# Reloading a residual in four column pieces, and moving a stream of weight reads to later blocks

## The chip, the cores and the metric

The kernel runs on all 8 cores of one Trainium2 chip. Every core works on its own 1024 tokens and reads the same weights; there is no exchange between cores. The metric is the device time of the slowest core, in microseconds (us).

## The reference

Two layers follow each other, both on `x = x + f(layernorm(x))`. The weights of the first are brought to -1, 0, 1 with one scale for a whole matrix, so the mean of |w| over the whole matrix must be known before the first weight can be rounded. Cut to what matters here:

```python
def bitlinear(x, w):                 # act: 8 bit per token, w: -1, 0, 1 / scale
    return act_quant(x) @ weight_quant(w).T
def weight_quant(w):
    scale = 1.0 / maximum(mean(abs(w)), 1e-05)      # mean over the whole matrix
    return clip(round(w * scale), -1, 1) / scale

x1  = x + bitlinear(ctx, o_w)                       # after attention
hn  = rmsnorm(x1, ffn_norm_w)
gate, val = split(hn @ ffn_up_w.T)                  # 8192 columns: up stage
y   = x1 + bitlinear(silu(gate) * val, ffn_down_w)  # 4096 -> 2048: down stage
x   = x + y                                         # the residual
# second layer: gate/up with 16384 columns, projection back to 2048
```

In the kernel `x1 + x` is formed once, called x2 here, and stored to HBM; the down stage adds its product to it.

## The kernel before

**Stages.** T = 1024 tokens are 8 token tiles of 128 (`tc` 0 to 7), D = 2048. The program is one list of instructions for each engine, written out by hand; engines wait for each other by named semaphores. SyncE (SP) and GpSimd (POOL) only issue DMAs, each in the order of its list, so whatever stands behind a waiting step of a list waits too. ScalarE (ACT) and VectorE (DVE) run their lists in order as well.

**Up stage** (TensorE line 527). 32 blocks `j`, each with two weight tiles (gate and value) and two token halves `th`: 4 groups of 16 matmuls of 512 columns. The weight tiles come through a ring of four buffers `upw`, issued by POOL (line 334): tile n waits until both halves of tile n-4 have been multiplied. During blocks 2 to 9 the DVE adds x to y1 (`x2_add`), POOL stores the sum to `x2_hbm` (line 339, semaphores `x2_stA` for the first four stores, `x2_stB` for the other four) and loads the next x tile (line 326), all in the same POOL list as the weight tiles. In the same stage the mean of |ffn_down_w| is finished. It takes 32 units of 128x2048; 8 of them are summed in an earlier stage, the other 24 are read here: SP loads them into the ring `dring` of four buffers of 1 MB (line 281), after a wait for `x2_stA`, because the ring lies where the first four stored tiles were. ScalarE sums one by `mean_unit` (line 707) at the middle of a block, in the number that `while done < min(24, 3 * (j - 7) // 2)` sets (line 851): one and two units in turn from block 8 on, all 24 by block 23. The DVE takes the sum at block 24.

**Down stage** (TensorE lines 567 and 557 to 561 ahead of it). The product silu(gate)*val is scaled and rounded by the DVE (`sv_scaled`, `svq_out`, 32 steps, semaphore `svq_v`). The output has four column windows `w` of 512, each for 8 token tiles in 8 PSUM banks, each bank the sum over 32 steps in 8 weight groups `c`. Window 0 runs group by group over all tiles, following the rounding; windows 1 to 3 run tiles 0 to 3 and then 4 to 7. Weights: SP loads 1 MB tiles into two buffers `wfsd` (line 287), ScalarE rounds them (`dn_round`: line 860, then line 868 once the old weights of that group are free), the DVE clips them (`dn_clip`, line 986). The DVE empties a bank with `dn_add` (line 1321): `xo = bank * a_dn + xo`, where `xo1_t(tc)` holds the residual x2. Window w+1 of a tile may start on its bank only when `xo_add` says that window w of the tile was added. In the DVE's list the seven clips of window 1 (units 8 to 14) stand ahead of the eight adds of window 0.

**Residual.** `xo1_t(tc)` lies where the f32 product of rounding steps was, so POOL reloads x2 tile by tile from tile 7 down to tile 0 as those steps finish (line 347, one DMA of 1 MB for each tile of 2048 columns). `dn_add` waits for its tile's load (`tile_ld`) in window 0 alone. After window 3 POOL stores the tiles (line 350).

The functions that the change touches:

Of the kernel before, what the change touches and what calls it, by code (L numbers as in the profile page):

```python
# [18 lines left out]
NTC, KD = 8, 16  # L19
# [28 lines left out]
def build_program():  # L48
# [18 lines left out]
    x2_hbm = nc.dram_tensor("x2_hbm", [T, D], F32, kind="Internal").ap()  # L67
# [11 lines left out]
    def S(name):  # L79
        if name not in sems:  # L80
            sems[name] = st.enter_context(nc.semaphore(name))
        return sems[name]
# [71 lines left out]
    def y1_t(tc):  # L154
        return PV(32 + tc * 8, 128, D, F32)
# [40 lines left out]
    def xo1_t(tc):  # L196
        return PV(32 + tc * 8, 128, D, F32)
# [44 lines left out]
    def sync(e):  # L242
        consts = ((cosT.rearrange("p (c f) -> p c f", c=8), cos_in.rearrange("(c p) f -> p c f", p=128)),
                  (sinT.rearrange("p (c f) -> p c f", c=8), sin_in.rearrange("(c p) f -> p c f", p=128)),
                  (identb, idb_in), (identf, idf_in), (quad, quad_in),
                  (mask0, mask0_in), (mask1, mask1_in))
        for dst, src in consts:
            e.dma_start(out=dst, in_=src).then_inc(S("const_ld"), 16)
        for i in range(48):
            if i < 40:  # L250
                if i >= 4:
                    e.wait_ge(S("mean_abs"), i - 3)
                e.dma_start(out=mring[i % 4], in_=wq_u[8 + i]).then_inc(S("mean_ld%d" % (i % 4)), 16)
            else:
                e.dma_start(out=wfix[i - 40], in_=wq_u[i - 40]).then_inc(S("wfix_ld%d" % (i - 40)), 16)

        e.wait_ge(S("tr_cp"), 16)
        e.wait_ge(S("mean_abs"), 48)
        for n in range(8, 48):
            m = n - 8  # L260
            if m >= 3:
                e.wait_ge(S("qk_a"), n - 4)
            e.dma_start(out=qring[m % 3], in_=wq_u[n]).then_inc(S("qw_ld%d" % (m % 3)), 16)
        e.drain().then_inc(S("end_sp"), 1)

        fence_wait(e, 1)

        def load_wo(n):
            if n < 2:
                e.wait_ge(S("at_pv"), 8 * (n + 1))  # L270
            else:
                e.wait_ge(S("ow_a"), n - 1)
            e.dma_start(out=ost[n % 2], in_=wo_u[n]).then_inc(S("ow_ld%d" % (n % 2)), 16)

        for n in range(16):
            load_wo(n)
        e.wait_ge(S("x2_stA"), 64)
        for n in range(24):
            if n >= 4:
                e.wait_ge(S("mean_abs"), 64 + n - 3)  # L280
            e.dma_start(out=dring[n % 4], in_=wdn_u[8 + n]).then_inc(S("dm_ld%d" % (n % 4)), 16)
        for n in range(32):
            if n < 2:
                e.wait_ge(S("up_mm"), 124 + 4 * n)
            else:
                e.wait_ge(S("dn_a"), n - 1)
            e.dma_start(out=wfsd[n % 2], in_=wdn_u[n]).then_inc(S("dw_ld%d" % (n % 2)), 16)
        for n in range(NTU):
            if n < 2:
                e.wait_ge(S("dn_a"), 31 + n)  # L290
            else:
                e.wait_ge(S("tw_sgn"), n - 1)
            e.dma_start(out=stg[n % 2], in_=wgu_u[n] if n < NGU else wpr_u[n - NGU]).then_inc(
                S("tw_ld%d" % (n % 2)), 16)
        for i in range(2):
            e.wait_ge(S("out_st%d" % i), 16 * NJ // 2)


    def gpsimd(e):
        e.dma_start(out=anw_s, in_=anw_in).then_inc(S("anw_ld"), 16)  # L300
        for tc in range(NTC):
            b = tc % 2
            if tc >= 2:
                e.wait_ge(S("y_done"), tc - 1)
            e.dma_start(out=x_s[b], in_=x_in[tc * 128:(tc + 1) * 128, :]).then_inc(S("x_ld%d" % b), 16)
        e.wait_ge(S("mean_abs"), 48)
        for r in range(24):
            w, p = r // 3, r % 3
            if r >= 4:
                v, q = (r - 4) // 3, (r - 4) % 3  # L310
                if q < 2:
                    e.wait_ge(S("mean_abs"), 48 + 2 * v + q + 1)
                else:
                    e.wait_ge(S("dn_part"), v + 1)
            e.dma_start(out=mring[r % 4], in_=wo_u[2 * w + p] if p < 2 else wdn_u[w]).then_inc(
                S("om_ld%d" % (r % 4)), 16)
        e.wait_ge(S("at_s"), 16)
        for tc in range(NTC):
            e.dma_start(out=y1_t(tc), in_=x_in[tc * 128:(tc + 1) * 128, :]).then_inc(S("tile_ld%d" % tc), 16)
        e.wait_ge(S("at_pv"), 32)  # L320
        e.dma_start(out=fnw_s, in_=fnw_in).then_inc(S("fnw_ld"), 16)
        e.wait_ge(S("o_mm"), 16)

        def load_x(k):
            t = (k + 4) % 8
            e.dma_start(out=xrd2[k % 2], in_=x_in[t * 128:(t + 1) * 128, :]).then_inc(S("xr_ld%d" % (k % 2)), 16)

        for k in range(2):
            load_x(k)
        e.wait_ge(S("o_mm"), 24)  # L330
        for n in range(64):
            if n >= 4:
                e.wait_ge(S("up_mm"), max(up_pos((n - 4) // 2, n % 2, 0), up_pos((n - 4) // 2, n % 2, 1)) + 1)
            e.dma_start(out=upw[n % 4], in_=wup_u[n]).then_inc(S("up_ld%d" % (n % 4)), 16)
            if 9 <= n < 25 and n % 2:
                k = (n - 9) // 2
                t = (k + 4) % 8
                e.wait_ge(S("x2_done"), k + 1)
                e.dma_start(out=x2_hbm[t * 128:(t + 1) * 128, :], in_=y1_t(t)).then_inc(
                    S("x2_stA" if k < 4 else "x2_stB"), 16)  # L340
                if k + 2 < 8:
                    load_x(k + 2)
        e.wait_ge(S("x2_stA"), 64)
        e.wait_ge(S("x2_stB"), 64)
        for tc in range(NTC - 1, -1, -1):
            e.wait_ge(S("svq_v"), 32 - 2 * tc)
            e.dma_start(out=xo1_t(tc), in_=x2_hbm[tc * 128:(tc + 1) * 128, :]).then_inc(S("tile_ld%d" % tc), 16)
        for tc in range(NTC):
            e.wait_ge(S("xo_add"), 24 + tc + 1)
            e.dma_start(out=xo1_hbm[tc * 128:(tc + 1) * 128, :], in_=xo1_t(tc)).then_inc(  # L350
                S("xo1_st%d" % min(tc, 2)), 16)
        e.wait_ge(S("xo1_st0"), 16)
        e.wait_ge(S("xo1_st1"), 16)
        e.wait_ge(S("xo1_st2"), 16 * 6)
        e.wait_ge(S("gu_mm"), 2 * NGU)
        for j in range(2):
            load_xo1(e, j)
        for j in range(NJ):
            e.wait_ge(S("out_ev"), 2 * j + 2)
            e.dma_start(out=out_hbm[j * 128:(j + 1) * 128, :], in_=outsc[j % 2]).then_inc(S("out_st%d" % (j % 2)), 16)  # L360
            if j + 2 < NJ:
                e.wait_ge(S("xo1_tr"), j + 1)
                load_xo1(e, j + 2)
# [335 lines left out]
    def scalar(e):  # L699
# [9 lines left out]
        for i in range(48):  # L709
            if i < 40:  # L710
                e.wait_ge(S("mean_ld%d" % (i % 4)), 16 * (i // 4 + 1))
                mean_unit(i, mring[i % 4], sink_s)
                tc = i // 5
# [37 lines left out]
        for i in range(97):  # L751
            w, tc = i // NTC, i % NTC
            if 1 <= i <= 64:
                j = i - 1
# [3 lines left out]
                             in_=ptb[j % 2][:, 0:512].rearrange("p (h c) -> p h c", h=4), func=AF.Copy).then_inc(  # L758
                                 S("tr_cp"), 1)
            elif i > 64:  # L760
                j = i - 1
# [81 lines left out]
        done = 0  # L843
        for n, (j, th) in enumerate(up_order):
            e.wait_ge(S("up_mm"), up_pos(j, 0, th) + 1)
            if j:
                e.wait_ge(S("up_sv"), sv_pos(j - 1, th) + 1)
            e.activation(out=silu_s[th], in_=pm[(j % 2) * 4 + th][:], func=AF.Silu).then_inc(S("up_silu"), 1)  # L848
            if j and th:
                sv_abs(j - 1)  # L850
                while done < min(24, 3 * (j - 7) // 2):
                    e.wait_ge(S("dm_ld%d" % (done % 4)), 16 * (done // 4 + 1))
                    mean_unit(64 + done, dring[done % 4], dring[done % 4], 72 + done)
                    done += 1
# [119 lines left out]
    def vector(e):  # L974
# [116 lines left out]
        for i in range(96):  # L1091
            w, tc = i // NTC, i % NTC
# [222 lines left out]
        def dn_add(w, tcs):  # L1315
            for tc in tcs:
                xo = xo1_t(tc)[:, w * 512:(w + 1) * 512]
                e.wait_ge(S("dn_out"), w * NTC + tc + 1)
                if w == 0:
                    e.wait_ge(S("tile_ld%d" % tc), 32)  # L1320
                e.scalar_tensor_tensor(out=xo, in0=pm[tc][:], scalar=a_dn[:, tc:tc + 1], op0=ALU.mult, in1=xo,  # L1321
                                       op1=ALU.add).then_inc(S("xo_add"), 1)

# [240 lines left out]
```

## Time and profile before

| what | value |
|---|---|
| runs of the kernel | 3095.08, 3375.23 and 3526.86 us; the median is 3375.23 |
| profiled execution | 3097.34 us |
| its span, slowest core (core 0) | 3095.6 us |
| spans of the 8 cores | 3083.9 to 3095.6 us, granted TensorE clock 0.974 to 0.977 |
| TensorE matmuls busy | 2778.7 us, 90% of the span |
| VectorE, ScalarE busy | 1714.5 us (55%), 1686.4 us (54%) |
| up stage, TensorE line 527 | from 822.0 to 1280.5 us |
| down stage, TensorE line 567 | from 1304.8 to 1556 us |

The profile describes one execution, on its slowest core. Times in it count from the start of the span. What lies around the span is the difference between 3097.34 and 3095.6, 1.7 us.

### The profile page before, as it was taken

The page shows a single profiled execution, that of the slowest core. Times are in us where ns is not written, and L with a number is a line of the kernel's source. Part 1 is how long each engine was busy: PE and PEld are TensorE (multiplying, and loading weights), DVE is VectorE, ACT ScalarE, POOL GpSimd, SP SyncE. Part 2 cuts the span into 40 slices and gives each one's busy share as a digit, 9 for nine tenths or more (in the row PEclk, how much of TensorE's full clock was granted, in tenths as well). Part 3 has the DMA queues.
Part 4 walks back from the last instruction along what each step waited for, and adds up shares of the span by engine and source line. Part 5 has one row for each costly group of instructions (what it writes and reads, how often), then busy time and mean ns, then how long its engine had stood idle before and what let it go on. Part 6 is the DMA issues. An engine that isn't in the chain of part 4 may idle for free.

```text
span 3095.6 us, 43178 instructions; the slowest of 8 cores (3083.9 to 3095.6 us)
## 1 busy us (share of the span) xinstructions
PE 2778.7 (90%) x15814; PEld 1403.5 (45%) x15814; DVE 1714.5 (55%) x2382; ACT 1686.4 (54%) x1621; POOL 99.7 (3%) x174
## 2 busy tenths in 40 slices
PE   0149999669998999779989999999999999999999
PEld 0024444444443444334445555555555555555554
DVE  5757750576432111461556666666666666565555
ACT  5678886466412332454746666666666665444443
POOL 0000000000010000000000000000000000000000
PEclk9999999769999999889999999999999999999999
DMA  9977762028299884473533333333333334455452
GB/s 304 336 241 236 247 204 90 14 77 277 42 196 247 197 174 77 129 245 109 190 136 137 137 137 136 137 137 134 133 133 134 136 136 163 150 177 164 155 172 96
DMA packets 78175, 500.83 MB, mean 162 GB/s; under 512 B 9872, under 2 KB 11152, under 8 KB 23440
## 3 DMA queue, kind: packets, MB, share of 16 engines
q1 hardware_dynamic: 53488, 370.14, 35.0%
q0 software_dynamic: 24480, 127.94, 16.7%
q8 instruction: 129, 2.11, 0.3%
q14 instruction: 78, 0.64, 0.1%
HBM read 506.43 MB, written 25.17 MB: 172 GB/s over the span
## 4 chain that ended last, share of the span: by engine, by line
PE 84%; DMA 6%; DVE 5%; issue 3%; ACT 1%; SPq 0%; DVEq 0%; ACTq 0%; POOLq 0%
PE pm L636 28%; PE pm L691 14%; PE pm L527 13%; PE pm L408 11%; PE pm L588 6%; PE pm L567 5%; DMA arena<-wq_u 4%; PE pm L514 4%; DVE arena L989 2%; DMA arena<-wup_u 2%; DVE arena L992 1%; DMA arena<-x_hbm 1%; DVE arena L986 1%; PE pm L377 1%; PE pm L681 0%
## 5 line engine op out<-in xcount | busy, mean ns | idle before, releaser
L989 DVE TENSOR_TENSOR arena<-arena 128x2048 bf16<-128x2048 bf16 (+5 forms) x826 | 877.0, 1069 | 95.7 <-DVE arena L989 45.1
L636 PE MATMUL pm<-arena 128*128 128x512 bf16 x4096 | 909.2, 380 | 4.7 <-DVE arena L1361 2.1
L902 ACT ACTIVATE arena<-arena 128x2048 bf16<-128x2048 f32 x192 | 366.7, 1910 | 558.5 <-DVE arena L989 558.5
L636 PEld LDWEIGHTS pm<-arena 128*128 128x128 bf16 x4096 | 396.1, 98 | 461.1 <-issue 11.0
L527 PE MATMUL pm<-arena 128*128 128x512 bf16 x2048 | 447.1, 381 | 10.3 <-DMA arena<-wup_u 10.3
L691 PE MATMUL pm<-arena 128*128 128x512 bf16 x2048 | 452.5, 379 | 0.2 <-issue 0.2
L989 DVE TENSOR_TENSOR arena<-arena,pm 128x512 f32<-128x512 f32 (+1 forms) x350 | 221.6, 681 | 356.7 <-PE pm L527 352.0
L905 ACT ACTIVATE arena<-arena 128x2048 bf16<-128x2048 f32 x192 | 366.6, 1909 | 63.4 <-PE pm L636 37.2
L408 PE MATMUL pm<-arena 128*128 128x512 bf16 x1536 | 344.9, 381 | 10.1 <-DVE arena L986 10.1
L527 PEld LDWEIGHTS pm<-arena 128*128 128x128 bf16 x2048 | 201.0, 98 | 254.8 <-issue 17.0
L691 PEld LDWEIGHTS pm<-arena 128*128 128x128 bf16 x2048 | 198.4, 98 | 227.6 <-issue 0.9
L986 DVE TENSOR_SCALAR arena<-pm 128x128 bf16<-128x128 f32 (+1 forms) x195 | 56.5, 290 | 429.2 <-PE pm L588 423.4
L567 PE MATMUL pm<-arena 128*128 128x512 bf16 x1024 | 226.5, 383 | 27.7 <-DVE arena L1321 16.6
L986 DVE TENSOR_SCALAR arena<-arena 128x2048 bf16<-128x2048 bf16 (+4 forms) x202 | 148.4, 748 | 150.1 <-ACT arena L868 70.7
L408 PEld LDWEIGHTS pm<-arena 128*128 128x128 bf16 x1536 | 148.2, 98 | 177.8 <-issue 13.7
L848 ACT ACTIVATE arena<-pm 128x512 f32<-128x512 f32 x64 | 38.2, 597 | 327.9 <-PE pm L527 326.9
L588 PEld LDWEIGHTS pm<-arena 128*128 128x128 bf16 x3072 | 187.5, 98 | 45.3 <-issue 0.7
L588 PE MATMUL pm<-arena 128*128 128x128 bf16 x3072 | 202.9, 219 | 0.2 <-DVE arena L989 0.2
L707 ACT ACTIVATE arena<-arena 128x2048 bf16<-128x2048 f32 (+1 forms) x88 | 167.7, 1906 | 48.4 <-DMA arena<-wq_u 47.4
L377 PE MATMUL pm<-arena 128*128 128x128 bf16 x384 | 39.7, 249 | 158.3 <-DVE arena L985 158.3
L567 PEld LDWEIGHTS pm<-arena 128*128 128x128 bf16 x1024 | 100.6, 99 | 152.5 <-issue 36.1
L989 DVE TENSOR_TENSOR arena<-pm,arena 128x512 f32<-128x512 f32 x192 | 124.5, 685 | 75.3 <-PE pm L408 60.1
(118 smaller groups left out, 1698.9 us busy)
## 6 DMA issues: line engine op xcount, KB each, us to landing
arena<-wgu_u SPq DMA_DIRECT2D x128, 1024.0 KB, 4.8
arena<-wq_u SPq DMA_DIRECT2D x88, 1024.0 KB, 10.7
arena<-wpr_u SPq DMA_DIRECT2D x64, 1024.0 KB, 5.5
arena<-wdn_u SPq DMA_DIRECT2D x56, 1024.0 KB, 6.6
arena<-wup_u POOLq DMA_DIRECT2D x64, 512.0 KB, 6.8
arena<-x POOLq DMA_DIRECT2D x24, 1024.0 KB, 12.6
arena<-wo_u POOLq DMA_DIRECT2D x16, 1024.0 KB, 8.7
arena<-wo_u SPq DMA_DIRECT2D x16, 1024.0 KB, 7.0
```

The lines of the kernel that those rows point to most:

```text
L408: mm = e.matmul(pm[i % 4][:], actT[:, k, tc, :], wq2[w % 2][:, k * 512:(k + 1) * 512], start=k == 0, stop=k == KD - 1)
L514: mm = e.matmul(pm[obank[i % 4]][:], actT[:, k, tc, :], wo2[w][:, k * 512:(k + 1) * 512], start=k == 0, stop=k == KD - 1)
L527: mm = e.matmul(pm[(j % 2) * 4 + g * 2 + th][:], upw[n % 4][:, k * 128:(k + 1) * 128], actT[:, k, th * 4:th * 4 + 4, :].rearrange("p t c - ...
L567: mm = e.matmul(pm[tc][:], svT[:, 31 - p, tc, :], wqd[c][:, kk * 512:(kk + 1) * 512], start=p == 0, stop=p == DN_K - 1)
L588: mm = e.matmul(gs_bank(n)[:, 0:128], quad, kc(wab[n % 2])[:, k, :], start=k == 0, stop=k == KD - 1)
L636: mm = e.matmul(pm[o % 5][:], kc(wqg[u % 3])[:, k, :], zT[th][:, k, :, :].rearrange("p t c -> p (t c)"), start=k == 0, stop=k == KD - 1)
L691: mm = e.matmul(pm[o % 5][:], kc(wqg[n % 3])[:, kk, :], h2_t(q * 16 + kk)[:, th * 512:(th + 1) * 512], start=q == 0 and kk == 0, stop=q == ...
L707: e.activation(out=sink, in_=src, func=AF.Abs, accum_out=msum[:, col:col + 1]).then_inc(S("mean_abs"), 1)
L902: e.activation(out=wab[n % 2], in_=stg[n % 2], func=AF.Abs).then_inc(S("tw_abs"), 1)
L905: e.activation(out=dst, in_=stg[n % 2], func=AF.Sign).then_inc(S("tw_sgn"), 1)
L986: return e.tensor_scalar(out=out, in0=in0, scalar1=s1, scalar2=s2, op0=op0, op1=op1)
L989: return e.tensor_tensor(out=out, in0=a, in1=b, op=op)
```

## The change

Three things:

- The residual is reloaded in quarters of 512 columns (256 KB). The first quarter of each tile keeps the place and the waits of the whole tile's load. Quarter w of a tile (w = 1 to 3) is issued when the add of quarter w-1 of that tile has finished, that is one window before it is used. `dn_add` waits for its quarter in every window.
- SP's reads for the mean in the up stage wait for the second four stores of x2 (`x2_stB`) where they waited for the first four (`x2_stA`).
- ScalarE sums two units a block, from block 12 to block 23, where it summed one and two in turn from block 8 to block 23.

```diff
@@ def sync(e)
-        e.wait_ge(S("x2_stA"), 64)
+        e.wait_ge(S("x2_stB"), 64)
         for n in range(24):
...
@@ def gpsimd(e)
         e.wait_ge(S("x2_stA"), 64)
         e.wait_ge(S("x2_stB"), 64)
+
+        def load_x2(tc, w):
+            e.dma_start(out=xo1_t(tc)[:, w * 512:(w + 1) * 512],
+                        in_=x2_hbm[tc * 128:(tc + 1) * 128, w * 512:(w + 1) * 512]).then_inc(S("tile_ld%d" % tc), 16)
+
         for tc in range(NTC - 1, -1, -1):
             e.wait_ge(S("svq_v"), 32 - 2 * tc)
-            e.dma_start(out=xo1_t(tc), in_=x2_hbm[tc * 128:(tc + 1) * 128, :]).then_inc(S("tile_ld%d" % tc), 16)
+            load_x2(tc, 0)
+        for w in range(1, 4):
+            for tc in range(NTC):
+                e.wait_ge(S("xo_add"), 8 * (w - 1) + tc + 1)
+                load_x2(tc, w)
...
@@ def scalar(e)
-                while done < min(24, 3 * (j - 7) // 2):
+                while done < min(24, 2 * (j - 11)):
...
@@ def vector(e), dn_add
                 e.wait_ge(S("dn_out"), w * NTC + tc + 1)
-                if w == 0:
-                    e.wait_ge(S("tile_ld%d" % tc), 32)
+                e.wait_ge(S("tile_ld%d" % tc), 16 * (w + 2))
```

## Rows read from the trace of the kernel before

**Rows 1.** Spans and mean granted clock of the slowest and the fastest core.
```profile
core 0: 3095.6 us, clock 0.974
...
core 2: 3083.9 us, clock 0.976
```

**Rows 2.** Timeline of TensorE, up stage: start, us, instructions, count, idle before and its releaser.
```profile
830.67 117.58 PE L527 MATMUL pm<-arena 128*128 128x512 bf16 x544
955.48 30.48 PE L527 MATMUL pm<-arena 128*128 128x512 bf16 x128 [7.23 <-DMA arena<-wup_u]
988.98 51.29 PE L527 MATMUL pm<-arena 128*128 128x512 bf16 x230 [3.02 <-DMA arena<-wup_u]
```

**Rows 3.** Timeline of POOL, up stage: the DMAs that it issues.
```profile
975.70 0.54 POOL L339 DMA_DIRECT2D x_hbm<-arena  x1 [2.49 <-DVE arena L989]
979.60 0.53 POOL L334 DMA_DIRECT2D arena<-wup_u  x1 [3.35 <-PE pm L527]
...
997.91 0.53 POOL L334 DMA_DIRECT2D arena<-wup_u  x1 [10.88 <-PE pm L527]
```

**Rows 4.** Timeline of SP from 850 us on: when the reads for the mean begin.
```profile
919.69 83.75 SPq L281 DMA_DIRECT2D arena<-wdn_u  x10
```

**Rows 5.** Three stretches of a block: busy PE, PEld, DVE, ACT, POOL; clock, DMA share, GB/s.
```profile
882.70:896.50 13.80, 13.80 (x66) 6.23 (x65) 4.70 (x5) 2.14 (x3) 2.12 (x4) 1.00 1.00 227
951.80:965.80 14.00, 10.32 (x36) 4.17 (x37) 0.57 (x1) 1.01 (x2) 0.55 (x2) 0.67 1.00 261
1108.60:1122.40 13.80, 13.80 (x66) 6.22 (x65) 2.51 (x3) 6.02 (x8) 1.04 (x3) 1.00 0.89 210
```

**Rows 6.** DMA queues from 1060 to 1140 us: packets, MB, share of 16 engines.
```profile
q0 software_dynamic: 1672, 6.13, 48.1%
q1 hardware_dynamic: 1240, 8.98, 37.7%
...
arena<-wup_u POOLq DMA_DIRECT2D x12, 512.0 KB, 6.3
```

**Rows 7.** Single issues of a weight tile, at 900.4, 941.9 and 1060.2: us to landing last.
```profile
arena<-wup_u POOLq DMA_DIRECT2D x1, 512.0 KB, 11.7
...
arena<-wup_u POOLq DMA_DIRECT2D x1, 512.0 KB, 29.1
...
arena<-wup_u POOLq DMA_DIRECT2D x1, 512.0 KB, 10.4
```

**Rows 8.** Timeline of TensorE, down stage, window 0 and the start of window 1.
```profile
1342.56 7.07 PE L567 MATMUL pm<-arena 128*128 128x512 bf16 x32 [0.48 <-DVE arena L986]
1350.11 13.97 PE L567 MATMUL pm<-arena 128*128 128x512 bf16 x64 [0.49 <-DVE arena L986]
1380.70 19.58 PE L567 MATMUL pm<-arena 128*128 128x512 bf16 x82 [16.61 <-DVE arena L1321]
```

**Rows 9.** The chain that ended last, down stage: start us, us, what.
```profile
1356.32 23.39 DMA arena<-x_hbm
1380.70 150.38 PE pm L567 x688
```

**Rows 10.** Timeline of DVE, from the end of the rounding to the first adds.
```profile
1357.89 3.70 DVE L986 TENSOR_SCALAR arena<-arena 128x2048 bf16<-128x2048 bf16 x6 [0.54 <-DVE arena L985]
1368.82 0.69 DVE L986 TENSOR_SCALAR arena<-arena 128x2048 bf16<-128x2048 bf16 x1 [7.22 <-ACT arena L868]
1379.80 5.36 DVE L1321 SCALAR_TENSOR_TENSOR arena<-pm,arena 128x512 f32<-128x512 f32 x8 [10.29 <-DMA arena<-x_hbm]
```

**Rows 11.** Timeline of ACT: the first step of weight unit 14.
```profile
1364.47 2.09 ACT L860 ACTIVATE arena<-arena 128x2048 f32<-128x2048 f32 x1 [5.27 <-DMA arena<-wdn_u]
```

**Rows 12.** Single DMA issues in the down stage, at 1331.9 (both) and at 1332 to 1338.
```profile
arena<-wdn_u SPq DMA_DIRECT2D x1, 1024.0 KB, 6.6
arena<-x_hbm POOLq DMA_DIRECT2D x1, 1024.0 KB, 9.7
...
arena<-wdn_u SPq DMA_DIRECT2D x1, 1024.0 KB, 12.8
```

**Rows 13.** Timeline of TensorE on core 2: where window 1 starts there.
```profile
1369.72 55.56 PE L567 MATMUL pm<-arena 128*128 128x512 bf16 x238 [15.13 <-DVE arena L1321]
```

## The prediction

> **What bounds the kernel now.** I read the spans of the cores first, then the page, then the timeline of TensorE, then the timelines of the engines that it waits for. The eight cores lie within 12 us of each other at one granted clock, and core 0 is the slowest [rows 1], so one core can be read for all. The page's table of busy time gives TensorE 90% of the span: what can be won is time in which it stands still or runs slowly, and the two stages that the change touches have one such place each.
>
> In the up stage a run of 544 matmuls takes 117.58 us, 0.2161 us each, so a block of 64 takes 13.83 us [rows 2]. Then the engine stands for 7.23 us, until a weight tile lands. The 128 matmuls behind the stall take 30.48 us where 128 at 0.2161 would take 27.66: 2.82 us more. The granted clock over that stall and what follows it is 0.67, a mean between the chip's two levels of 2.4 and 1.2 GHz; it was 1.00 before TensorE stood still [rows 5]. A second stall shows 3.02 us of idle [rows 2]; with the slow matmuls behind it, it is best read from the POOL list, whose issues follow TensorE at a fixed distance: 997.91 less 979.60 is 18.31 us where a block takes 13.83, so 4.48 us [rows 3].
>
> Why did those tiles come late? SP's reads for the mean begin at 919.69 [rows 4], while stores of x2 and loads of x still run. Already before that, a block with a store, a load of x and two weight tiles keeps the 16 DMA engines at a share of 1.00 [rows 5], yet a weight tile lands after 11.7 us there [rows 7]. With the mean's reads on top it takes 29.1 us [rows 7]. What it may take follows from the ring: tile n is issued when tile n-4 is done, a block and a half before its first use, 1.5 times 13.83 or 20.7 us. 11.7 is under it, 29.1 above.
>
> In the down stage window 0 ends on TensorE at 1350.11 + 13.97 = 1364.08, and window 1 starts at 1380.70 after 16.61 us idle, released by the DVE's line 1321 [rows 8]. The DVE waited 10.29 us for the residual [rows 10], and the chain names that wait: the load of tile 0, issued at 1356.32, lands 23.39 us later [rows 9]. One step more hides behind it: the add stands behind the clip of unit 14, done only at 1369.51 because ScalarE's unit 14 started at 1364.47, after 5.27 us of waiting for its weights [rows 10, 11]. Those loads land after 12.8 us, once eight residual loads of 1 MB share the engines, and after 6.6 us when the first of them has only just been issued [rows 12]. The 688 matmuls behind the stall take 150.38 us against 688 times 0.2161 or 148.68: 1.70 us of slow clock [rows 9].
>
> **The change, part by part.**
>
> *Mean reads later (up stage).* SP now waits for the last store. It is issued at 975.70 [rows 3], on a time axis that holds the first stall of 7.23 + 2.82 = 10.05 us, so at 965.6 without it. With 8 to 12 us to land, about the 9.7 of the transfer of the same size in rows 12, the reads begin at about 975, when no store and no load of x is left. Blocks 2 to 9 are then like the block from 882.7 to 896.5 throughout: share 1.00, landing 11.7, no stall [rows 5, 7]. That removes 10.05 + 4.48 = 14.53 us. Its bounds: nothing won, if stores and x loads alone end in a backlog; all 14.53 otherwise. I take all of it, since 11.7 is 9 us from the 20.7 that matter. The first unit is summed in the middle of block 12. The run that starts at 830.67 begins in the middle of block 0 (32 of its 64 matmuls are done), so that is 12 times 13.83 later, near 997 [rows 2], over 20 us after the reads begin: ScalarE isn't held up, nor is the silu behind the unit, for which TensorE waits.
>
> *Two units a block, blocks 12 to 23.* The work on ScalarE is the same 24 units; a block with two of them shows it busy 6.02 us of 13.80 [rows 5]: hidden. DMA is what it costs. From 1060 to 1140 there are 80/13.83 = 5.78 blocks, thus 11.57 weight tiles and 8.98/1.049 = 8.56 reads for the mean. Queue 0 takes 48.1% of 80 us for the first, 3.33 us each, queue 1 37.7% for the second, 3.52 us each [rows 6]. Two and two are 13.70 us of 13.83 a block. That is nearly full, but the block with two units has 0.89 [rows 5], and a weight tile lands after 10.4 us in such a stretch [rows 7], half of the 20.7 allowed. The reads have even more time, two blocks. Cost: 0, and if the cover were gone, a stall like the second one, 4.48 us, for each block. All 24 are summed by block 23 as before, so what waits for the mean at block 24 isn't moved.
>
> *Residual in quarters.* Before window 1 it moves 2 MB where it moved 8. By rows 12 the weight loads then land like the first, in 6.6 us. Unit 14: its load is issued when ScalarE has written unit 12, and that waits for group 4 of window 0, done just before 1342.56 [rows 8]; +2 us for the write gives 1344.6, +6.6 gives 1351.2. Its last step waits for group 6 of window 0, in the middle of the row that starts at 1350.11: 1357.1. So it ends near 1359.1, and its clip runs right behind the six clips that end at 1361.59 [rows 10], at 1362.2. The residual's quarter of tile 0 is issued at 1356.32 as before. No row shows a 256 KB residual load. The nearest are the 1 MB one that lands in 9.7 us and the weight tile's 6.3 [rows 6, 12]; I take 6, or 1362.3. The first add then ends at 1363.1, before TensorE is done with window 0 at 1364.08, and the next seven follow at 0.67 us each (5.36 for eight [rows 10]) against 0.86 us for a tile's four matmuls. The stall goes with its slow clock: 16.61 + 1.70 = 18.31 us. Bounds: with 9.7 us the quarter lands at 1366.0, the add ends at 1366.8 and 2.7 us of idle stay; if the clip of unit 14 stays at 1369.51 as well, TensorE starts at 1370.4, 6.3 us stay, and I would give 1.7 for slow clock: 10.3 won. What is late next: nothing inside window 1, as its weights 8 to 13 are clipped by 1361.6.
>
> *Quarters 1 to 3 and their waits.* 24 further DMAs stand in POOL's list ahead of the stores of line 350; POOL has nothing else there. 0.53 us each as for the weight tiles [rows 3], so eight take 4.3 us. Those of window 1 are out by about 1370, and the first is needed at the middle of window 1, 128 matmuls or 27.7 us after 1364.08. Even a landing of 23.39 us [rows 9] would hide. Behind the DVE's new wait stand the clips for the next window, and TensorE needs both only 27.7 us later still. The last quarters leave at the end of window 2, a window before the stores. Cost: 0; a late one costs nothing until it is later than that.
>
> **The sum** against the profiled execution: 3097.34 - 14.53 - 18.31 = 3064.5 us, 1.1% less. Other cores have the same stalls (core 2 stands for 15.13 us at the same place [rows 13]), and core 0 starts as the slowest, so I keep its sum: 3064. The profiled time is 2.3 us above the lowest of the three runs and 278 below their median of 3375.23; the forecast is for an execution like the profiled one.
>
> **The rivals.**
>
> *The quarter of tile 0 is held up on its way out.* It is issued while the DVE runs its densest stretch, steps of 0.62 us back to back until 1361.59, then the clip of unit 14 [rows 10]. If the DMA starts only behind them, at 1362.2, and lands 3 to 6 us later, TensorE stands 2 to 5 us longer: 3067 to 3070. For it: the tile 0 load is slow, 23.39 us. Against: so are others when the engines are shared by eight of them, and the first issue of the stage lands in 9.7 us with the DVE as busy. 13%. The Trainium skill has this rule in SBUF — State Buffer, SBUF: two separate sides: GpSimd writes the descriptors of its DMAs through a port that VectorE holds in its fast two-port modes. By that rule more and smaller DMAs from GpSimd beside a busy VectorE are the wrong way; issuing them from SP would be its answer.
>
> *Only the down stage is relieved.* Stores and loads of x are at a share of 1.00 on their own [rows 5], so tiles could drift past 20.7 us by block 9. It speaks against this that 11.7 is far below, and that x loads end two blocks earlier than the stores. Then 18.31 are won: 3079. 9%.
>
> *Only the up stage is relieved*, because unit 14 or the quarter stays late: 3097.34 - 14.53 - 0 to 10.3, so 3073 to 3083. 5%. *The change does neither*, as the backlog is the chip's and not the order's: 3097. 3%.
>
> *Slower than before.* Two units a block and two weight tiles need more DMA time than a block has. Decides: more than 13.83 us for four transfers, by rows 6 it is 13.70. Each of the twelve blocks would then stall like the second one, 12 times 4.48 = 54 us, less the 32.8 won: 3118. Against it: the first 20.7 - 10.4 or 10 us of backlog are hidden, so the excess must be well over 1 us a block. 4%. In the Trainium skill, DMA: Bandwidth & Descriptors, Queues, rings and completion order, each DMA engine takes its queues in turn, packet by packet; by that rule the weight tiles, alone in queue 0 from block 10 on, would get their half whatever SP has queued. No run here shows it.
>
> **How the numbers follow.** The forecast, both stalls gone within 1.5 us, has 66%: 3064, with 3 us less or 5 more by which core ends last, and the 0.3% or 9 us by which executions differ. With the held-up quarter and the two half cases 93% are named. The range runs from 3055 (forecast less 9) to 3083, the top of the half cases, and leaves out 3097, 3118 and what the differences push over its ends. A measurement of this kernel tells about 2% from no change. 2% is 62 us, and the two stalls together are 33, so faster by over 2% has only the 2% for something unseen; slower by over 2% needs twice the stalls of the slow rival: 2%; within 2%: 96%.
>
> **What would show it.** In the up stage of the changed kernel TensorE has no idle that ends in a wup_u DMA, the block pitch is 13.83 from 830 to the end, and SP's first mean read starts near 975. In blocks 12 to 23 the share is 0.9 to 1.0 and tiles land in under 20 us. In the down stage window 1 follows window 0 with under 1.5 us idle; the first add starts near 1362 less the 14.5 won before, that is near 1348; the waits of the DVE name no x_hbm. The prediction is wrong if the clip of unit 14 still waits for wdn_u, if the quarter of tile 0 takes over 8 us, or if a wup_u wait appears in blocks 2 to 9 or 12 to 23.

## The result and the profile after

| | before | after |
|---|---|---|
| median of the runs | 3095.88 us (five runs) | 3065.64 us (four runs) |
| profiled execution | 3097.34 us | 3068.68 us |
| spans of the 8 cores in it | 3083.9 to 3095.6 us | 3055.4 to 3067.0 us |

The ratio is 0.9904 with a 95% interval of 0.9892 to 0.9917: faster by about 30 us, clear of noise and well under 2%. Single runs of 3200 to 3500 us, in which the cores of one die run at a lower clock, occur with both kernels; medians, ratios and intervals here leave them out. The forecast was 3064 us, 1.1% less, in a range of 3055 to 3083.

The spans first. Core 0, the slowest before [rows 1], has lost 36.4 us; the slowest core is now core 6, at 3067.0, and it was at 3085.6 before. From the slowest core to the slowest it is 28.6 us.

```profile
core 0: 3059.2 us, clock 0.980
...
core 6: 3067.0 us, clock 0.977
```

TensorE in the up stage, core 0 (start, us, instructions), and SP's reads for the mean. The whole stretch up to the small matmul of the mean is one row with no idle in it, where [rows 2] had two stops; 352.40/1632 is 0.2159 us a matmul, so the slow clock is gone with them. The reads begin at 971.89, after the last store, and no longer at 919.69 [rows 4].

```profile
830.30 352.40 PE L536 MATMUL pm<-arena 128*128 128x512 bf16 x1632
```
```profile
971.89 154.73 SPq L281 DMA_DIRECT2D arena<-wdn_u  x24
```

What that does to the DMA engines: two stretches of a block on core 6 (columns as in [rows 5]; the DMA share stands before the last number), one with a store, a load of x and two weight tiles but no read, one with two units. Both are full, at full clock; on the other cores the first has a DMA share of 0.89 to 1.01 and the second of 0.98 to 1.02. Below them the queues of core 0 from 1020 to 1103 us. Against [rows 6] queue 1 has gone from 37.7% to 48.6%, and a weight tile takes 8.8 us, not 6.3. That is the price of two units a block, and the 20.7 us of cover hide it.

```profile
923.80:937.60 13.80, 13.80 (x66) 6.26 (x65) 4.70 (x5) 2.13 (x4) 2.11 (x5) 1.00 1.04 225
1020.60:1034.40 13.80, 13.80 (x66) 6.27 (x64) 2.51 (x3) 6.02 (x8) 1.06 (x2) 1.00 1.03 230
```
```profile
q0 software_dynamic: 1728, 6.29, 49.3%
q1 hardware_dynamic: 1731, 12.61, 48.6%
...
arena<-wdn_u SPq DMA_DIRECT2D x12, 1024.0 KB, 9.1
arena<-wup_u POOLq DMA_DIRECT2D x12, 512.0 KB, 8.8
```

The down stage on core 0: TensorE's row now runs through the end of window 0 and into window 1, where [rows 8] had 16.61 us of idle. On VectorE the clip of unit 14 is now the seventh of one group without a gap, where it waited 7.22 us for ScalarE [rows 10], and the adds follow 0.26 us behind it.

```profile
1334.81 90.38 PE L576 MATMUL pm<-arena 128*128 128x512 bf16 x418 [0.49 <-DVE arena L995]
```
```profile
1342.57 4.30 DVE L995 TENSOR_SCALAR arena<-arena 128x2048 bf16<-128x2048 bf16 x7 [0.52 <-DVE arena L994]
1347.14 5.36 DVE L1329 SCALAR_TENSOR_TENSOR arena<-pm,arena 128x512 f32<-128x512 f32 x8 [0.26 <-DMA arena<-x_hbm]
```

Core 6 is the one core of eight that still stands there: TensorE waits 2.62 us, as its adds waited 2.38 us for the quarter of tile 0, which landed after 9.4 us and not 6.0. The last row is that quarter's issue.

```profile
1351.21 74.15 PE L576 MATMUL pm<-arena 128*128 128x512 bf16 x335 [2.62 <-DVE arena L1329]
```
```profile
1347.24 0.69 DVE L995 TENSOR_SCALAR arena<-arena 128x2048 bf16<-128x2048 bf16 x1 [1.16 <-ACT arena L877]
1350.32 5.36 DVE L1329 SCALAR_TENSOR_TENSOR arena<-pm,arena 128x512 f32<-128x512 f32 x8 [2.38 <-DMA arena<-x_hbm]
```
```profile
arena<-x_hbm POOLq DMA_DIRECT2D x1, 256.0 KB, 9.4
```

A ledger of all cores shows where 28 us went. Each column is the time from the first start of one group of instructions to that of the next: up-stage matmuls (line 527, after: 536), the small transposes behind them (557, 566), the first add of window 0 (1321, 1329), the first matmul of the second layer (636, 645), the last matmul of that same line.

```text
                     up stage   to first add   windows 1 to 3   second layer
core 0   before       463.5        94.3            176.5          1017.9
         after        448.7        76.8            175.4          1015.3
core 6   before       459.4        92.6            176.5          1018.0
         after        448.7        80.2            176.4          1018.9
mean of 8, before     459.5        93.2            177.0          1016.5
         after        448.7        76.9            175.7          1016.8
```

Core 0 won 14.8 us in the up stage and 18.6 in the down stage (17.5 and 1.1), as its own rows promised (14.53 and 18.31). The mean core won 10.8 and 17.6: its stalls were shorter. After the change every core takes 448.5 to 448.8 us for the up stage, so a core could only win as much as it had stood. Another 2.6 us of core 0's 36.4 come from the second layer, where the change does nothing.

### The profile page after: what moved, and what is told of

The parts are those of the page before. It is cut to its first block, busy times and chain, and to the rows that moved or that the text cites. A ratio compares the mean times of both kernels' runs of the same rounds, so it can differ in the third digit from the quotient of the medians.

```text
span 3067.0 us, 43250 instructions; the slowest of 8 cores (3055.4 to 3067.0 us)
## 1 busy us (share of the span) xinstructions
PE 2775.1 (90%) x15814; PEld 1403.1 (46%) x15814; DVE 1715.1 (56%) x2382; ACT 1686.6 (55%) x1621; POOL 113.9 (4%) x198
## 4 chain that ended last, share of the span: by engine, by line
PE 86%; DVE 5%; DMA 5%; issue 3%; ACT 1%; SPq 0%; DVEq 0%; ACTq 0%; POOLq 0%
PE pm L645 29%; PE pm L536 14%; PE pm L700 14%; PE pm L417 11%; PE pm L597 6%; PE pm L576 5%; DMA arena<-wq_u 4%; PE pm L523 4%; DVE arena L998 2%; DVE arena L1001 1%; DVE arena L995 1%; PE pm L386 0%; PE pm L690 0%; PE pm L478 0%; ACT arena L716 0%
## 5 line engine op out<-in xcount | busy, mean ns | idle before, releaser
L417 PE MATMUL pm<-arena 128*128 128x512 bf16 x1536 | 344.7, 381 | 10.1 <-DVE arena L995 10.1
L576 PE MATMUL pm<-arena 128*128 128x512 bf16 x1024 | 226.7, 384 | 13.4 <-DVE arena L995 10.8
L716 ACT ACTIVATE arena<-arena 128x2048 bf16<-128x2048 f32 (+1 forms) x88 | 167.8, 1906 | 50.2 <-DMA arena<-wq_u 48.6
```

What stands on the lines that cost most here:

```text
L417: mm = e.matmul(pm[i % 4][:], actT[:, k, tc, :], wq2[w % 2][:, k * 512:(k + 1) * 512], start=k == 0, stop=k == KD - 1)
L576: mm = e.matmul(pm[tc][:], svT[:, 31 - p, tc, :], wqd[c][:, kk * 512:(kk + 1) * 512], start=p == 0, stop=p == DN_K - 1)
L716: e.activation(out=sink, in_=src, func=AF.Abs, accum_out=msum[:, col:col + 1]).then_inc(S("mean_abs"), 1)
```

## The experiments

All run in rounds with the kernel before on the same chip; times are set against it by ratio. Lines of code are those of the changed kernel unless said.

### Either half alone

The residual in quarters, with the up stage as before:

```diff
-        e.wait_ge(S("x2_stB"), 64)
+        e.wait_ge(S("x2_stA"), 64)
...
-                while done < min(24, 2 * (j - 11)):
+                while done < min(24, 3 * (j - 7) // 2):
```

> The residual in quarters, with the up stage as it was before. Theory (two separate stalls, each with its slow clock): the stall ahead of window 1 goes, 18.3 us, and the up stage keeps its stall of 14.5 us on weight tiles, so 3096 - 18 = 3078 us, ratio 0.994. Rival (the stalls hang together, or a later handover eats one of them): under 12 us won here and more than 18 in the other half.

Ratio 0.9951 (0.9935 to 0.9966), 15 us less. TensorE on core 0: the stops for weight tiles are back, three on this core, and window 1 starts without one (core 2 stands there for 2.31 us, three others for under 0.5).

```profile
943.05 15.62 PE L536 MATMUL pm<-arena 128*128 128x512 bf16 x64 [2.26 <-DMA arena<-wup_u]
959.16 13.97 PE L536 MATMUL pm<-arena 128*128 128x512 bf16 x64 [0.49 <-DMA arena<-wup_u]
975.90 209.05 PE L536 MATMUL pm<-arena 128*128 128x512 bf16 x960 [2.77 <-DMA arena<-wup_u]
...
1337.25 83.04 PE L576 MATMUL pm<-arena 128*128 128x512 bf16 x384 [0.49 <-DVE arena L995]
```

The later reads and two units a block, with the residual in whole tiles:

```diff
@@ on the kernel before
-        e.wait_ge(S("x2_stA"), 64)
+        e.wait_ge(S("x2_stB"), 64)
...
-                while done < min(24, 3 * (j - 7) // 2):
+                while done < min(24, 2 * (j - 11)):
```

> The later mean reads and the two units a block, with the residual loaded as whole tiles. Theory: 14.5 us less, 3081.5 us, ratio 0.995; no idle of TensorE in the up stage, and 15 to 17 us idle ahead of window 1 with the clip of unit 14 again late. Rival (not additive): less than 8 us won.

Ratio 0.9964 (0.9950 to 0.9979), 11 us less. The mirror image (rows of core 0, TensorE, then VectorE): no stop in the up stage; ahead of window 1 13.94 us of idle (13.6 to 16.1 over the eight cores), the clip of unit 14 late by 4.19 and the adds waiting 10.66 us for the residual.

```profile
825.53 352.40 PE L527 MATMUL pm<-arena 128*128 128x512 bf16 x1632
...
1357.91 62.30 PE L567 MATMUL pm<-arena 128*128 128x512 bf16 x280 [13.94 <-DVE arena L1321]
```
```profile
1345.65 0.69 DVE L986 TENSOR_SCALAR arena<-arena 128x2048 bf16<-128x2048 bf16 x1 [4.19 <-ACT arena L868]
1357.01 5.36 DVE L1321 SCALAR_TENSOR_TENSOR arena<-pm,arena 128x512 f32<-128x512 f32 x8 [10.66 <-DMA arena<-x_hbm]
```

15 and 11 make 26, and the whole change gives 28 to 30: the halves are separate and add up within the intervals. Each is some 3 us below what core 0's rows gave. In the up stage the ledger has such a difference between core 0 and the mean core (14.8 against 10.8 us); in the down stage it has only 1.0 us of it (18.6 against 17.6), and the rest lies within the intervals, which reach from 10 to 20 us and from 6 to 15.

### What in the up stage does the harm

Only the gate goes back; two units a block from block 12 stay:

```diff
-        e.wait_ge(S("x2_stB"), 64)
+        e.wait_ge(S("x2_stA"), 64)
```

> The changed kernel with the reads for the mean let go after the first four stores again (x2_stA), two units a block from block 12 kept. SP then issues four reads of 1 MB near 920 and stops until block 12. Theory (stores, x loads and weight tiles alone fill the DMA engines, so whatever comes on top stays as backlog until the x traffic ends): 4 times 3.5 or 14 us of DMA time on top, weight tiles land after 11.7 + 14 = 26 us where 20.7 are allowed, TensorE stalls once for 3 to 7 us in blocks 8 to 9 plus up to 3 of slow clock, and the kernel takes 5 to 9 us more than the changed one. Rival (only the steady stream of one and two units a block does harm, a burst of four is absorbed): no stall and the time of the changed kernel within 2 us.

Ratio 0.9927 (0.9912 to 0.9943), against 0.9909 and 0.9904 for the changed kernel: 5 to 7 us are lost, though the intervals overlap. The profile is clearer. Every core has a stop for a weight tile (2.5 to 5.6 us), the slowest weight tile lands after 22.6 to 25.5 us where the changed kernel has 12.5 to 14.3, and the up stage takes 455.0 us in the mean, 6.3 more. Core 0, TensorE and SP:

```profile
947.87 152.44 PE L536 MATMUL pm<-arena 128*128 128x512 bf16 x694 [5.57 <-DMA arena<-wup_u]
```
```profile
914.32 185.22 SPq L281 DMA_DIRECT2D arena<-wdn_u  x19
```

So four reads, 4 MB once, thrown onto engines that are already full, stop TensorE 28 us later (942.3 less 914.3). The theory holds, with its size; the rival falls. By subtraction, the steady stream that came after them in the kernel before adds the rest, 10.8 - 6.3 = 4.5 us in the mean. The gate could not be tried alone with the old pace: ScalarE would wait in block 8 for reads that wait for a store of block 9, whose sum needs ScalarE. The two edits of the up stage belong together for that reason.

The rival on the other side, more DMA time a block than a block has, was priced at 4.48 us a block in the prediction, 54 us for twelve blocks. Three units a block in blocks 16 to 23 make it real:

```diff
-                while done < min(24, 2 * (j - 11)):
+                while done < min(24, 3 * (j - 15)):
```

> The changed kernel with three mean units a block, in blocks 16 to 23. Two weight tiles and three reads are 2 x 3.33 + 3 x 3.52 = 17.2 us of DMA time in a block of 13.83, 3.4 us too much, for eight blocks. Theory (backlog adds up, and is hidden only as far as the weight tiles' 20.7 us allow, 10 us over what they take now): 27 us of backlog, of which the ring of four reads keeps SP from queueing more than 4 MB, so weight tiles land after 15 to 20 us, ScalarE waits for reads, and TensorE stalls for 0 to 17 us in all, 3066 to 3083 us. Rival (weight tiles, alone in their queue, get their half of the DMA engines whatever SP has queued): weight tiles stay under 15 us, no stall for a weight tile; what is late is the reads, which ScalarE waits for, and TensorE stalls only if that wait exceeds a block, time within 2 us of the changed kernel or more only through ScalarE.

Ratio 0.9906 (0.9884 to 0.9927), the changed kernel's time. Core 0 from 1060 to 1170 us: the engines are full, split 50.5 to 49.2 between the queues; a read takes 19.6 us but a weight tile 11.4 (13.0 to 13.5 at most on all cores), and it is ScalarE that waits, 38.6 us in all (31 to 40 on the other cores). TensorE doesn't stop in the up stage, on any core.

```profile
q1 hardware_dynamic: 2595, 18.83, 50.5%
q0 software_dynamic: 2412, 8.77, 49.2%
...
arena<-wdn_u SPq DMA_DIRECT2D x17, 1024.0 KB, 19.6
arena<-wup_u POOLq DMA_DIRECT2D x16, 512.0 KB, 11.4
```
```profile
ACT arena L716 <- DMA arena<-wdn_u: 38.6, 14, 4.3
```
```profile
825.12 352.19 PE L536 MATMUL pm<-arena 128*128 128x512 bf16 x1599
```

The rival expectation holds and the theory doesn't: weight tiles that are alone in their queue, and need less than half of the engines' time, aren't late when the other queue is overfull. The near-even split proves little by itself: 16 weight tiles at 3.33 us are 48% of these 110 us anyway, so queue 0 got what it needed and queue 1 the rest. The Trainium skill has each DMA engine take its queues in turn, packet by packet (DMA: Bandwidth & Descriptors, Queues, rings and completion order); the landing times agree with that.

The harm in the kernel before fits the same account. From 882.7 to 896.5 us, ahead of the reads, queue 0 with its stores, x loads and weight tiles had the engines to itself and filled them (first row, core 0). From 919.7 to 948, with the reads in queue 1, it was left with 55.4% (48.0 to 53.4% on the other cores), and its weight tiles landed late:

```profile
q0 software_dynamic: 569, 3.12, 99.6%
```
```profile
q0 software_dynamic: 655, 3.58, 55.4%
q1 hardware_dynamic: 517, 3.84, 44.6%
...
arena<-wup_u POOLq DMA_DIRECT2D x4, 512.0 KB, 26.1
```

So what queue 1 took was missing from a queue that needed all of it. That stores and x loads in a queue of their own would have spared the weight tiles isn't shown; no run moved them.

### What is left ahead of window 1

The changed kernel again, for the chip of the three runs beside it:

> The changed kernel once more, on the chip of the runs beside it, so that they have a time to be set against. Both theories: 25 to 30 us under the kernel before, no idle on weight tiles in the up stage, 0 to 3 us ahead of window 1.

Ratio 0.9909 (0.9893 to 0.9924). One core of eight stands for 0.24 us, the others not at all.

The first quarter of tiles 0 to 3 loaded ahead of window 0, to another place:

```diff
+        e.wait_ge(S("up_maxT"), 1)
+        for tc in range(4):
+            e.dma_start(out=xq0_t(tc), in_=x2_hbm[tc * 128:(tc + 1) * 128, 0:512]).then_inc(
+                S("tile_ld%d" % tc), 16)
-        for tc in range(NTC - 1, -1, -1):
+        for tc in range(NTC - 1, 3, -1):
...
-                e.scalar_tensor_tensor(out=xo, in0=pm[tc][:], scalar=a_dn[:, tc:tc + 1], op0=ALU.mult, in1=xo,
+                e.scalar_tensor_tensor(out=xo, in0=pm[tc][:], scalar=a_dn[:, tc:tc + 1], op0=ALU.mult,
+                                       in1=xq0_t(tc) if w == 0 and tc < 4 else xo,
```

> The changed kernel with the first quarter of tiles 0 to 3 loaded ahead of window 0 into 8 KB that are free by then, and read from there by the first four adds. Theory (what is left on the slowest cores is the landing of tile 0's quarter, 9.4 us on core 6 of the profiled run, 2.6 us of idle): no wait of the adds for x_hbm on any core, the first add runs right behind the clip of unit 14, and the slowest core gains 0 to 3 us. Rival (the clip of unit 14 is as late as the quarter): idle ahead of window 1 on some core stays over 1 us, time as the changed kernel.

Ratio 0.9918 (0.9904 to 0.9933). No add waits for the residual, yet three cores stand, for 3.4, 4.7 and 3.7 us. Core 3, TensorE and VectorE: the clip of unit 14 comes 5.49 us late, and the adds stand right behind it.

```profile
1348.22 72.07 PE L583 MATMUL pm<-arena 128*128 128x512 bf16 x326 [4.68 <-DVE arena L1336]
```
```profile
1346.72 0.69 DVE L1002 TENSOR_SCALAR arena<-arena 128x2048 bf16<-128x2048 bf16 x1 [5.49 <-ACT arena L884]
1347.33 5.35 DVE L1336 SCALAR_TENSOR_TENSOR arena<-pm,arena 128x512 f32<-128x512 f32 x8
```

The rival holds in that idle stays: with the quarters out of the way the clip is the next thing late, by 3.9 to 5.5 us on the three cores. In the changed kernel it was late by 1.16 us on one core and on none in the run again, so it was not as late there; the early loads may themselves have delayed it. The clip put behind the adds, with the quarters of the change:

```diff
-        for c in range(7):
+        for c in range(6):
             dn_clip(8 + c)
         dn_add(0, range(8))
+        dn_clip(14)
         dn_clip(15)
```

> The changed kernel with the clip of unit 14 behind the eight adds of window 0 in VectorE's list; the residual's quarters as in the change. Theory (the quarter of tile 0 lands 6 to 9 us after its issue and is the later of the two waits on most cores): the first adds still wait for x_hbm, idle ahead of window 1 on one or two cores as before, time within 2 us of the changed kernel. Rival (the clip is what holds the adds): no idle ahead of window 1 on any core and 2 to 4 us less.

Ratio 0.9910 (0.9889 to 0.9931). The adds wait for the residual by 0.4 to 2.1 us on four cores, TensorE stands 0.5 us on one, and the time is the changed kernel's, as the theory said. Both together:

> Both: the first quarters of tiles 0 to 3 loaded ahead of window 0 and the clip of unit 14 behind the adds. Theory (the two late things, the quarter and the clip, each set the slowest core in some executions): no idle over 0.5 us ahead of window 1 on any of eight cores, 2 to 4 us less than the changed kernel. Rival (the slowest core is set elsewhere): idle gone, time within 1 us of it.

Ratio 0.9908 (0.9892 to 0.9923), a median of 3060.5 us where the changed kernel beside it has 3061.2. No core stands ahead of window 1; core 0, TensorE and the adds, now 2.6 us ahead of the end of window 0 (1343.25):

```profile
1329.28 91.03 PE L583 MATMUL pm<-arena 128*128 128x512 bf16 x413 [0.49 <-DVE arena L1002]
```
```profile
1340.66 5.35 DVE L1336 SCALAR_TENSOR_TENSOR arena<-pm,arena 128x512 f32<-128x512 f32 x8
```

The idle is gone and no time is won that can be measured: here too the rival, the slowest core is set elsewhere. The traces show where. From the first matmul of the up stage to the end the eight cores take 2237.3 to 2240.0 us in this run and 2237.5 to 2239.7 in the changed kernel beside it, and their up stages begin at 814.1 to 817.4 and at 814.4 to 819.6 us. So most of what parts the slowest core from the fastest lies ahead of both stages. It is no version that beats the change.

### Volume, order and the issuing engine

Halves in place of quarters, 4 MB ahead of window 1:

```diff
-            e.dma_start(out=xo1_t(tc)[:, w * 512:(w + 1) * 512],
+            e.dma_start(out=xo1_t(tc)[:, w * 1024:(w + 1) * 1024],
...
-        for w in range(1, 4):
-            for tc in range(NTC):
-                e.wait_ge(S("xo_add"), 8 * (w - 1) + tc + 1)
-                load_x2(tc, w)
+        for tc in range(NTC):
+            e.wait_ge(S("xo_add"), tc + 1)
+            load_x2(tc, 1)
...
-                e.wait_ge(S("tile_ld%d" % tc), 16 * (w + 2))
+                e.wait_ge(S("tile_ld%d" % tc), 16 * (w // 2 + 2))
```

> The residual in halves of 1024 columns: 4 MB ahead of window 1, where the changed kernel has 2 and the kernel before 8; the other halves after the adds of window 0. Theory (the volume ahead of window 1 sets it): 13 us of DMA time for the halves and 4 weight loads of 3.4 in some 30 us, nearly full; tile 0's half lands after 8 to 14 us, 1 to 6 us idle ahead of window 1 on most cores, 1 to 6 us more than the changed kernel. Rival (any volume below the full one will do): idle under 1 us on all cores.

Ratio 0.9931 (0.9911 to 0.9950), about 6 us more than the changed kernel, with overlapping intervals. All eight cores stand, for 2.1 to 6.4 us, 4.3 in the mean. Core 7, TensorE and VectorE, shows both waits half-way back: the clip 3.85 us late, then the half 3.46.

```profile
1350.65 69.51 PE L575 MATMUL pm<-arena 128*128 128x512 bf16 x310 [6.40 <-DVE arena L1328]
```
```profile
1345.60 0.69 DVE L994 TENSOR_SCALAR arena<-arena 128x2048 bf16<-128x2048 bf16 x1 [3.85 <-ACT arena L876]
1349.76 5.36 DVE L1328 SCALAR_TENSOR_TENSOR arena<-pm,arena 128x512 f32<-128x512 f32 x8 [3.46 <-DMA arena<-x_hbm]
```

With 2 MB ahead of window 1 TensorE stands 0.0 to 0.7 us (means of eight cores, in the five runs that have this down stage unchanged), with 4 MB 4.3 us, and with 8 MB, in the kernel before and in the up-stage half alone, 13.6 to 16.7 us on each core. The volume sets it, as the theory had it.

The other 1536 columns at once, behind the first quarters:

```diff
-        for w in range(1, 4):
-            for tc in range(NTC):
-                e.wait_ge(S("xo_add"), 8 * (w - 1) + tc + 1)
-                load_x2(tc, w)
+        for tc in range(NTC):
+            e.dma_start(out=xo1_t(tc)[:, 512:2048],
+                        in_=x2_hbm[tc * 128:(tc + 1) * 128, 512:2048]).then_inc(S("xq_rest"), 16)
...
-                e.wait_ge(S("tile_ld%d" % tc), 16 * (w + 2))
+                if w == 0:
+                    e.wait_ge(S("tile_ld%d" % tc), 32)
+                else:
+                    e.wait_ge(S("xq_rest"), 128)
```

> The first quarters as in the change, and the other 1536 columns of all tiles right behind them in POOL's list, without waiting for the adds: 6 MB at 1341 us and after. Theory (only what stands ahead of the first quarters matters): quarters and idle ahead of window 1 as in the changed kernel, the weight loads of units 15 and 16 take 10 to 13 us, which the 24 us up to their use hide; time within 2 us of the changed kernel. Rival (leaving quarters 1 to 3 until one window ahead is what makes room for unit 14 and 15): the clip of unit 15 or the second window's adds come late and TensorE stands for over 3 us inside window 1.

Ratio 0.9915 (0.9896 to 0.9935), the changed kernel's time within 2 us. The bulk takes 20.0 us to land and the weight loads beside it 12.4 (core 0, issues from 1335 to 1356), and TensorE, here as on the other seven cores, runs through all of windows 1 to 3 regardless:

```profile
arena<-x_hbm POOLq DMA_DIRECT2D x8, 768.0 KB, 20.0
arena<-wdn_u SPq DMA_DIRECT2D x2, 1024.0 KB, 12.4
```
```profile
1334.76 158.59 PE L575 MATMUL pm<-arena 128*128 128x512 bf16 x719
```

Six cores stand ahead of window 1, for 0.5 to 2.6 us, 0.9 in the mean of eight; that may be its cost or chance. So what helps is that the first quarters go out ahead of the rest, not that quarters 1 to 3 wait for one window ahead.

Last, who issues the quarter that is needed first:

```diff
             e.dma_start(out=wfsd[n % 2], in_=wdn_u[n]).then_inc(S("dw_ld%d" % (n % 2)), 16)
+            if n == 14:
+                e.wait_ge(S("svq_v"), 32)
+                e.dma_start(out=xo1_t(0)[:, 0:512], in_=x2_hbm[0:128, 0:512]).then_inc(S("xq_sp"), 16)
...
-            load_x2(tc, 0)
+            if tc:
+                load_x2(tc, 0)
...
-                e.wait_ge(S("tile_ld%d" % tc), 16 * (w + 2))
+                if tc or w:
+                    e.wait_ge(S("tile_ld%d" % tc), 16 * (w + (2 if tc else 1)))
+                else:
+                    e.wait_ge(S("xq_sp"), 16)
```

> The changed kernel with the first quarter of tile 0 issued by SP in place of POOL, at the same moment (after the last rounding step, ahead of the load of weight unit 15). In the changed kernel it lands 6.0 us after its issue on core 0 and 9.4 on core 6, with VectorE busy throughout. Theory (it shares the DMA engines with the 1 MB weight load in flight): 5 to 9 us from SP too, time within 2 us of the changed kernel. Rival (VectorE's dense stretch keeps GpSimd from writing its descriptors): 3 to 4 us from SP, 2 us or more sooner.

Ratio 0.9910 (0.9893 to 0.9927). From SP the quarter lands after 4.4, 6.2, 6.6, 5.0, 5.3, 6.2, 4.5 and 5.6 us on cores 0 to 7, 5.5 in the mean; from POOL it was 5.6 and 5.5 in the mean of eight cores in the two runs of the changed kernel (3.7 to 9.4). The row is core 0's.

```profile
arena<-x_hbm SPq DMA_DIRECT2D x1, 256.0 KB, 4.4
```

No difference in the mean: VectorE's dense stretch doesn't hold up POOL's issue here by anything that these landings show. The rule of the Trainium skill that VectorE can lock GpSimd out of the port through which it writes its descriptors (SBUF — State Buffer, SBUF: two separate sides) shows nothing at this place. The 9.4 us on core 6 are a single value. A 1 MB weight load that SP issued within the same 0.6 us took 10.1 us there, so a load from the other engine was slow too; why on that core stays open.

## Why the prediction was right, and where not

- *Two stalls, one in each stage, each with slow matmuls behind it.* Shown: 14.8 and 18.6 us on core 0, against 14.53 and 18.31, and each half alone takes its own away.
- *Reads on top of stores and x loads are what makes weight tiles late.* Shown by the gate put back: 4 MB alone bring back 6.3 of 10.8 us. Stores, x loads and weight tiles alone nearly fill the engines (0.89 to 1.04 in the stretch above) and still stop nothing, as forecast.
- *Two units a block are hidden.* Right in the result; the landing rose from 6.3 to 8.8 us.
- *The second wait behind the first, the clip of unit 14.* Right: it left with the volume, comes back in the halves, and is late again on three cores where quarters are loaded ahead of window 0.
- *The quarter lands after 6 us.* 6.0 on core 0, 5.6 in the mean. Its margin was thin, 1 us against the end of window 0, and one core in eight missed it. On that core two of the prediction's own signs of being wrong came up, over 8 us for the quarter and over 1.5 us of idle; the adds of four cores still wait for x_hbm, three of them for under 0.5 us.
- *The sum of core 0 is the kernel's.* This step was off. "Other cores have the same stalls" was read from one row of the place where core 2 stands nearly as long. In the up stage core 2 stood 5.2 us where core 0 stood 10.2. The metric is the slowest core: core 0 lost its excess and others took its place, so 32.8 forecast became 28 to 30 measured, near the mean core's 28.4 (10.8 + 16.3 + 1.3). That the total is off by only 1.1 us is partly luck: the sum starts from an execution 1.5 us above the median before, which makes up for more than half of the 2.6 us by which the gain came out smaller (30.2 us between the medians).
- *The slow rival's price.* Wrong: more DMA time than a block has stops ScalarE, which has time, and not TensorE. At 4.48 us a block the eight blocks with three units would have cost 36 us; none was measured in the up stage.
- *The chances.* The named cases add up to 100% (66, 13, 9, 5, 3 and 4), and yet 2% are given to something unseen. The time doesn't hang on it.
- *The rival of the held-up quarter.* Its idle occurred on core 6, for 2.6 us. Over the five runs with this down stage 14 of 40 cores stand ahead of window 1, for 2.6 us at most. VectorE as the cause isn't borne out: the issue from SP is no faster in the mean.

The second layer holds another part of the difference between cores. After the change it takes 1015.3 us on cores 0, 1 and 5, 1017.3 to 1017.6 on cores 2, 3, 4 and 7, and 1018.9 on core 6. TensorE's granted clock goes with it: from 1500 to 1600 us, where the second layer begins, it is 0.98 on the first three cores, 0.95 on the four and 0.93 on core 6 (rows of cores 0, 2 and 6; columns as in [rows 5], the clock stands third from the end). Of the 7.8 us by which core 6 ends behind core 0, 3.4 lie ahead of the first add, 1.0 in windows 1 to 3 and 3.6 here. Why the clock comes back later on some cores stays open; no run looked into it.

```profile
1500.00:1600.00 100.00, 85.50 (x575) 45.98 (x574) 66.21 (x103) 47.85 (x63) 2.13 (x4) 0.98 0.38 133
```
```profile
1500.00:1600.00 100.00, 85.38 (x544) 45.20 (x551) 65.64 (x101) 49.13 (x64) 2.13 (x4) 0.95 0.35 128
```
```profile
1500.00:1600.00 100.00, 86.83 (x559) 46.29 (x557) 62.56 (x99) 47.61 (x65) 2.14 (x4) 0.93 0.38 141
```

## What to carry to other kernels

When a load is late, ask which queue it sits in and who else is in it: an overfull neighbour queue did no harm here, while a burst of 4 MB beside a queue that was just full stopped TensorE 28 us later. Split a reload so that what is needed first goes out first, by bytes ahead of the deadline; when the rest goes mattered little. And where the metric is the slowest core, work out the sum for each core: a stall that is longest on today's slowest core pays only down to the next one.

## What the runs showed of the hardware

- With queue 1 overfull, a 1 MB read in it took 19.6 us from issue to landing and the weight tiles of queue 0 took 11.4 us, in the same 110 us. The queue that needed less than half of the engines' time (48%) wasn't late. Where queue 0 by itself had filled them (99.6%), reads in queue 1 left it 55.4%, and its weight tiles took 26.1 us.
- A 256 KB load took 3.7 to 9.4 us from issue to landing beside 1 MB weight loads when POOL issued it (16 loads, 5.6 in the mean), and 4.4 to 6.6 us when SP did (eight loads, 5.5 in the mean); a quarter of the bytes isn't a quarter of the 1 MB load's 9.7 us [rows 12].
